# Filling slot 0 of a mixture of experts from the first six tiles of tokens, and running its first layer within the routing of the last tile

## The chip, the cores and the metric

The kernel runs on one core of one Trainium2 chip, as one program. The metric is the device time of one execution in microseconds (us). The core has TensorE (PE in the profile), VectorE (DVE), ScalarE (ACT), GpSimd (POOL) and SyncE (SP, which only issues DMAs here), each with its own queue of instructions, joined by semaphores written out by hand.

## The reference

A graph attention layer and a linear attention ("the mix") are added to x; the result is normalised and goes through eight experts, of which each token takes two:

```
xn = layernorm(x)
x  = x + gnn(xn, src, dst) + mix(xn)                 # x: 1250 x 1024
xf = rmsnorm(layernorm(x)) * ln_w
vals, idx = top_k(xf @ Wg + bg, 2);  w = softmax(vals)
for e in range(8):
    y = (silu(xf @ W1a[e] + b1a[e]) * (xf @ W1b[e] + b1b[e])) @ W2[e] + b2[e]
    out += w_e[:, None] * y                          # w_e: 0 for tokens that did not choose e
x = x + out
```

## The kernel before

The 1250 tokens are 10 tiles of 128 (`NT`). Each f32 factor is held as a high and a low f16 part, and one product is three matmuls: `split_mm` (L303) issues them as L307, L308 and L310. Copies of the low part are DVE's, of the high part ACT's.

**The mix and the routing.** `mix_body` on PE (L1202) runs over the tiles t. It issues six of eight steps of the mix of tile t, then `route_turn(t - 1)` (eight transposes, L1188), the last two steps, and `route(t - 1)` (logits, L1199). A step is six matmuls. Behind the mix, DVE adds x (`x2m`, L1687), takes the statistics, and ACT normalises (`xfm`, L884), which `route_turn` waits for. `top2` on DVE (L1655) turns logits into one-hot masks; `mask` and the running sums `before` of all tiles are what ranks are made of. `fconv_act`/`fconv_dve` split one chunk of the first expert's W1 per tile. `tiles` (L287) runs a body as t = 0, a loop, and a number of peeled turns.

**The order behind the last tile, on PE** (L1215 to L1283): 12 matmuls on zeros (`idle`, L973), `route_turn(9)`, `route(9)`, 6 of zeros, the ranks of all tokens (L1222 to L1224), 22 of zeros, 20 narrow matmuls that place token numbers into slots (L1229), 20 of zeros, 20 that place the gates (L1280), and the transposes of slot 0's rows (`turn_g(0)`, L1245). DVE works out ranks, positions and one-hot rows (`oh_row`, L1755) before the placing, and the gates' one-hots (`oh_gate`, L1773) behind it. POOL then gathers a slot's 128 rows of `xf` by an indirect DMA (`gather`, L655).

**The slots.** A slot is 128 tokens of one expert; an expert takes its tokens divided by 128, rounded up, and this input needs 23 slots. Per slot s, PE runs `turn_hid(s - 1)` (L1248), `turn_g(s + 1)` (L1236), the first layer `up(s)` (L1256, 48 matmuls) and the second layer of the slot before, `down(s - 1)` (L1268, 24 matmuls). DVE adds biases (L1809), multiplies by Silu (`hid`, L1813), makes the low parts of the transposes (`xgt_low`, `hidt_low`), adds into the output (`y_out`, L1797 and L1800), and converts weights (`econv_dve`, L362). Before slot 0 PE runs `up(0)` and `turn_g(1)` alone. Of each expert's twelve chunks of weights the first six are converted in the turn of the expert before (three ahead of the biases of its first slot, three behind), the other six behind its last slot.

**SP's queue.** `load_expert` (L457) loads twelve chunks of 512 KB, each when its staging buffer `est` has been converted. Ahead of it stand, in order: the last two tiles' stores, the first expert's four chunks of W2 (L505 to L507, each waiting for a conversion), and `load_biases(0, 0)`.

## Time and profile before

| | us |
|---|---|
| median of 3 runs | 1195.72 (1195.71 to 1196.56) |
| the profiled execution, its own time | 1196.99 |
| its span | 1195.2 |
| PE busy | 1157.2 (97%) |
| DVE busy | 797.6 (67%) |
| ACT busy | 378.2 (32%) |
| POOL busy | 184.4 (15%) |

Times in the views are us from the start of the span. A busy PE is not PE at its peak: its clock has two levels, and the granted clock of a stretch is given as a share of the full one.

### The profile page before, as it was taken

The page shows a single profiled execution, that of the slowest core. Times are in us where ns is not written, and L with a number is a line of the kernel's source. Part 1 is how long each engine was busy: PE and PEld are TensorE (multiplying, and loading weights), DVE is VectorE, ACT ScalarE, POOL GpSimd, SP SyncE. Part 2 cuts the span into 40 slices and gives each one's busy share as a digit, 9 for nine tenths or more (in the row PEclk, how much of TensorE's full clock was granted, in tenths as well). Part 3 has the DMA queues.
Part 4 walks back from the last instruction along what each step waited for, and adds up shares of the span by engine and source line. Part 5 has one row for each costly group of instructions (what it writes and reads, how often), then busy time and mean ns, then how long its engine had stood idle before and what let it go on. Part 6 is the DMA issues. An engine that isn't in the chain of part 4 may idle for free.

```text
span 1195.2 us, 19570 instructions
## 1 busy us (share of the span) xinstructions
PE 1157.2 (97%) x6581; PEld 614.4 (51%) x6582; DVE 797.6 (67%) x1382; ACT 378.2 (32%) x537; POOL 184.4 (15%) x182
## 2 busy tenths in 40 slices
PE   8999999999999999999999999889999999999994
PEld 4444565566555666654444555444555545554552
DVE  6875577647753778648896777757485674847543
ACT  5522223213222232223443332245152442524210
POOL 3500011001100111100002121011222222212211
PEclk9999999999999999999999999889999999999998
DMA  7301154213431334314345464289774956646321
GB/s 261 119 27 53 36 114 105 69 61 85 106 87 46 123 129 135 127 59 116 93 111 153 163 205 143 84 279 386 245 261 147 337 176 250 249 169 224 118 70 50
DMA packets 106445, 172.48 MB, mean 144 GB/s; under 512 B 52346, under 2 KB 53162, under 8 KB 106384
## 3 DMA queue, kind: packets, MB, share of 16 engines
q1 hardware_dynamic: 49648, 113.19, 27.3%
q0 software_dynamic: 13984, 48.00, 12.1%
q10 hardware_dynamic: 42752, 10.49, 4.8%
q8 instruction: 36, 0.59, 0.2%
q14 instruction: 25, 0.20, 0.1%
HBM read 128.76 MB, written 34.22 MB: 136 GB/s over the span
## 4 chain that ended last, share of the span: by engine, by line
PE 88%; DVE 4%; DMA 3%; ACT 2%; issue 2%; ACTq 1%; DVEq 0%; SPq 0%; POOL 0%; POOLq 0%
PE ps L307 27%; PE ps L310 26%; PE ps L308 26%; PE ps L1051 2%; PE ps L1245 2%; PE ps L973 1%; DMA x_in<-in_x 1%; PE ps L1253 1%; PE ps L1188 1%; DMA eb<-in_b 1%; DVE stats L1352 1%; ACTq L772 1%; ACT w L320 1%; DVE kmax L1568 0%; PE ps L1003 0%
## 5 line engine op out<-in xcount | busy, mean ns | idle before, releaser
L307 PE MATMUL ps<-w,xt 128*128 128x512 f16 x480 | 182.5, 380 | 1.6 <-DVE q_s L1636 1.0
L308 PE MATMUL ps<-w,xt 128*128 128x512 f16 x480 | 182.3, 380 | 0.0
L310 PE MATMUL ps<-w,xt 128*128 128x512 f16 x480 | 182.2, 380 | 0.0
L307 PE MATMUL ps<-ew,xgt 128*128 128x512 f16 x368 | 140.2, 381 | 1.8 <-DVE xgt L1787 1.8
L308 PE MATMUL ps<-ew,xgt 128*128 128x512 f16 x368 | 140.0, 380 | 0.0
L310 PE MATMUL ps<-ew,xgt 128*128 128x512 f16 x368 | 109.9, 380 | 0.0
L307 PE MATMUL ps<-h,adj 128*128 128x342 f16 x300 | 88.9, 308 | 0.0
L308 PE MATMUL ps<-h,adj 128*128 128x342 f16 x300 | 88.7, 307 | 0.0
L1809 DVE SCALAR_TENSOR_TENSOR ga<-ps,eb 128x512 f32<-128x512 f32 x23 | 15.8, 687 | 103.3 <-PE ps L310 100.8
L310 PEld LDWEIGHTS ps<-w,xt 128*128 (+1 forms) x480 | 47.0, 98 | 56.9 <-issue 0.6
L307 PEld LDWEIGHTS ps<-w,xt 128*128 (+1 forms) x480 | 47.0, 98 | 54.9 <-issue 3.0
L308 PEld LDWEIGHTS ps<-w,xt 128*128 (+1 forms) x480 | 47.0, 98 | 51.2 <-issue 0.3
L922 ACT ACTIVATE ga<-ga 128x512 f32<-128x512 f32 x23 | 14.5, 630 | 186.0 <-DVE ga L1809 186.0
L667 POOL DMA_INDIRECT out<-acc,slot_out x23 | 34.3, 1493 | 242.5 <-DVE acc L1800 227.5
L307 PE MATMUL ps<-ew,hidt 128*128 128x512 f16 x184 | 69.7, 379 | 1.8 <-DVE hidt L1792 1.8
L308 PE MATMUL ps<-ew,hidt 128*128 128x512 f16 x184 | 69.7, 379 | 0.0
L362 DVE SCALAR_TENSOR_TENSOR ew<-est,lnw_up,ew 128x1024 f16<-128x1024 f32 x56 | 69.1, 1278 | 0.7 <-ACT ew L356 0.3
L599 POOL DMA_DIRECT2D cnt_scratch<-cnt_sb x27 | 20.9, 773 | 293.1 <-ACT cnt_sb L758 293.1
L307 PE MATMUL ps<-xt,w 128*128 128x512 f16 (+1 forms) x192 | 65.2, 339 | 0.0
L308 PE MATMUL ps<-xt,w 128*128 128x512 f16 (+1 forms) x192 | 60.9, 339 | 0.0
L356 ACT ACTIVATE ew<-est,lnw_up 128x1024 f16<-128x1024 f32 x56 | 60.8, 1140 | 0.0
L308 PE MATMUL ps<-m,qt 128*128 128x512 f16 x160 | 60.6, 379 | 0.0
(289 smaller groups left out, 2173.8 us busy)
## 6 DMA issues: line engine op xcount, KB each, us to landing
est<-in_W1a SPq DMA_DIRECT2D x64, 256.0 KB, 4.4
est<-in_W1b SPq DMA_DIRECT2D x64, 256.0 KB, 5.5
est<-in_W SPq DMA_DIRECT2D x32, 512.0 KB
stage<-in_wqkv SPq DMA_DIRECT2D x48, 256.0 KB, 2.7
cnt<-cnt_scratch POOLq DMA_DIRECT2D x10, 640.0 KB, 5.2
cnt_scratch<-cnt_sb POOLq DMA_DIRECT2D x26, 240.0 KB, 2.7
x_in<-in_x SPq DMA_DIRECT2D x10, 512.0 KB, 4.2
x<-in_x SPq DMA_DIRECT2D x10, 512.0 KB, 3.2
```

The lines of the kernel that those rows point to most:

```text
L307: pe.matmul(o, lhs[0], rhs[n][0], start=first, stop=False, skip_group_check=True)
L308: pe.matmul(o, lhs[0], rhs[n][1], start=False, stop=False, skip_group_check=True)
L310: mm = pe.matmul(o, lhs[1], rhs[n][0], start=False, stop=last, skip_group_check=True)
L320: act.activation(w_sb[j % 2][0][:, ds(2 * i + u, 1), :], stage[u][:, :], ACT.Copy, scale=W_UP).then_inc(w_hi, 1)
L356: act.activation(ew[slot][0][:, c, :], est[s][:, :], ACT.Copy, scale=lnw_up[:, c:c + 1] if c < KD else W_UP).then_inc(ew_hi, 1)
L362: dve.scalar_tensor_tensor(ew[slot][1][:, c, :], est[s][:, :], lnw_up[:, c:c + 1] if c < KD else W_UP, ew[slot][0][:, c, :], ALU.mult, ALU ...
L599: pool.dma_start(cnt_block(PACK * b, n), cnt_sb[b % 2][:, 0:n, :]).then_inc(cnt_st[b % 2], 16)
L667: pool.indirect_dma_start(out=out, out_offset=bass.IndirectOffsetOnAxis(ap=slot_out[:, s:s + 1], axis=0), in_=acc[:, :], in_offset=None, b ...
L922: act.activation(ga[:, :], ga[:, :], ACT.Silu).then_inc(silu_done, 1)
L1051: mm = pe.matmul(ps[:, 7, j * COLS:(j + 1) * COLS], lhs_w[r][:, q, :], rhs_w[r][:, q, :], start=(j == 0 and q == 0), stop=(q == GROUP - 1) ...
L1245: mm = pe.transpose(ps[:, b, k * P:(k + 1) * P], (xg_second if isinstance(s, int) and s == 1 else xg)[:, (4 * b + k) * P:(4 * b + k + 1) * ...
L1809: dve.scalar_tensor_tensor(g[:, :], ps[:, 2 + b, :], 1.0 / (F_UP * W_UP), eb[slot][:, b * F:(b + 1) * F], ALU.mult, ALU.add).then_inc(ab_d ...
```

## The change

- In the seventh mix turn (t = 7) the ranks of expert 0's tokens within tiles 0 to 5 are worked out (`rank_first`, `ranks_first`), the first 128 of them placed (`place_first`), and their rows gathered (POOL, ahead of its last addition). If there are fewer than 128, later ranks are shifted, so that slot 0 counts as full.
- In the last mix turn, behind four steps, these rows are transposed (`turn_first`).
- `up_first`, slot 0's first layer, replaces the zeros around the last tile's routing: four steps, `route_turn(9)`, one step, `route(9)`, two steps, ranks, one step, 18 zeros. 22 zeros follow the placing.
- DVE does slot 0's bias additions (`gated`) ahead of the gates' chain and its `hidden` behind it. The gates' matmuls move behind `turn_g(1)`. ACT converts the first expert's W2 right behind the mix, DVE behind `hidt_low(0)`.
- SP loads two chunks of W2 ahead of the mix and two before its last stores; the biases then wait for no conversion.
- Three turns of the mix are peeled on DVE and ACT, where one was.

```diff
-    SLOTS = (TOPK * N + NE * (P - 1)) // P
+    SLOTS = (TOPK * N + P + NE * (P - 1)) // P
+    TE = 6
...
-                        sp.wait_ge(gate_mm, 1)
+                        sp.wait_ge(mix_done, NT)
...
+            def load_second(c):
+                sp.dma_start(est[c % 4][:, :], W2[0:1, (c - KD) * P:(c - KD + 1) * P, :]).then_inc(est_ld[c % 4], 32)
+
+            load_second(KD + 2)
+            load_second(KD + 3)
             with sp.Fori(0, NT // 2 - 1) as i:
                 for u in range(2):
                     load_first(2 * i + u, u)
                     mix_io(2 * i + u, u, i + 1, True)
-            for u in range(2):
-                mix_io(NT - 2 + u, u, NT // 2, False)
-            for c in range(KD, NC):
+            mix_io(NT - 2, 0, NT // 2, False)
+            for c in range(KD, KD + 2):
                 sp.wait_ge(ew_done, c + 3)
-                sp.dma_start(est[c % 4][:, :], W2[0:1, (c - KD) * P:(c - KD + 1) * P, :]).then_inc(est_ld[c % 4], 32)
+                load_second(c)
+            mix_io(NT - 1, 1, NT // 2, False)
...
-            for t in range(NT):
+            for t in range(NT - 1):
                 x_plus(t, t % 2)
-
+            for u in range(2):
+                pool.wait_ge(xf_st[u], 16 * (TE // 2 + 1))
+            pool.wait_ge(slots_ready, 1)
+            pool.indirect_dma_start(out=xg_second[:, :], out_offset=None, in_=xf_dram[0:TE * P, :],
+                                    in_offset=bass.IndirectOffsetOnAxis(ap=slot_early[:, 0:1], axis=0)).then_inc(xg_second_ld, 16)
+            x_plus(NT - 1, (NT - 1) % 2)
 
             for u in range(2):
                 pool.wait_ge(xf_st[u], 16 * (NT // 2 + 1))
                 pool.wait_ge(x2_st[u], 16 * (NT // 2 + 1))
-            pool.wait_ge(slots_ready, 1)
+            pool.wait_ge(slots_ready, 2)
...
             def gather(s):
-                if s > 1:
-                    pool.wait_ge(xg_mm, 2 if s == 2 else 2 * s)
+                if s != 2:
+                    pool.wait_ge(xg_mm, 2 * s)
                 pool.indirect_dma_start(out=(xg_second if s == 1 else xg)[:, :], out_offset=None, in_=xf_dram,
                                         in_offset=rows_at(s)).then_inc(xg_second_ld if s == 1 else xg_ld, 16)
...
-            gather(0)
             gather(1)
-            pool.wait_ge(slots_ready, 2)
+            pool.wait_ge(slots_ready, 3)
             used = pool.value_load(toti[0:1, 2, NE - 1:NE], min_val=NE, max_val=SLOTS)
             gather(2)
...
+            def first_high():
+                for b in range(2):
+                    act.wait_ge(xg_mm, b + 1)
+                    act.activation(xgt_first[0][:, 4 * b:4 * b + 4, :], ps[:, b, :].rearrange("p (k n) -> p k n", k=4), ACT.Copy,
+                                   scale=F_UP).then_inc(xgt_hi, 1)
...
+                if isinstance(t, int) and t == NT - 2:
+                    first_high()
...
-            tiles(act, mix_act)
+            tiles(act, mix_act, 3)
+            for c in range(KD, NC):
+                econv_act(act, 0, 0, c)
             act.wait_ge(wd_ready, 1)
             act.activation(wexp[:, :], wdiff[:, :], ACT.Exp).then_inc(we_ready, 1)
...
-            xgt_high(0)
-            for c in range(KD, NC):
-                econv_act(act, 0, 0, c)
...
-                mix(t, u, slice(0, KD - 2))
+                if isinstance(t, int) and t == NT - 1:
+                    mix(t, u, slice(0, 4))
+                    turn_first()
+                    mix(t, u, slice(4, KD - 2))
+                else:
+                    mix(t, u, slice(0, KD - 2))
                 if isinstance(t, int) and t == 0:
                     pe.wait_ge(g_free, G_BASE[J_Q + 1] + NT + 2)
+                if isinstance(t, int) and t == TE + 1:
+                    rank_first()
                 if not (isinstance(t, int) and t == 0):
                     route_turn(t - 1, 1 - u)
                 mix(t, u, slice(KD - 2, KD))
                 if not (isinstance(t, int) and t == 0):
                     route(t - 1)
+                if isinstance(t, int) and t == TE + 1:
+                    place_first()
+
+            def rank_first():
+
+                pe.wait_ge(mask_ready, 1)
+                pe.matmul(ps[:, 7, 300:300 + TE], tri[:, :], mask[:, 0:TE, 0], start=True, stop=False, skip_group_check=True)
+                pe.matmul(ps[:, 7, 300:300 + TE], ones_b[:, :], before[:, 0:TE, 0], start=False, stop=True, skip_group_check=True)
+                pe.matmul(ps[:, 7, 308:309], ones_b[:, :], before[:, TE, 0:1], start=True, stop=True, skip_group_check=True).then_inc(rank_mm, 1)
+
+            def place_first():
+                pe.wait_ge(place_ready, 1)
+                for t in range(TE):
+                    mm = pe.matmul(ps[:, 7, 312:313], oh_early[:, t, :], tok_early[:, t:t + 1], start=(t == 0), stop=(t == TE - 1), skip_group_check=True)
+                mm.then_inc(place_mm, 1)
+
+            def turn_first():
+                pe.wait_ge(xg_second_ld, 16)
+                pe.wait_ge(x2_ready, NT + 1)
+                for b in range(2):
+                    for k in range(4):
+                        mm = pe.transpose(ps[:, b, k * P:(k + 1) * P], xg_second[:, (4 * b + k) * P:(4 * b + k + 1) * P], ident[:, :])
+                    mm.then_inc(xg_mm, 1)
+
+            def up_first(part):
+
+                if part.start == 0:
+                    pe.wait_ge(ew_done, KD + 4)
+                    pe.wait_ge(xgt_done, 2)
+                for k in range(KD)[part]:
+                    mm = split_mm(pe, [ps[:, b, :] for b in range(2)], [xgt_first[p][:, k, :] for p in range(2)],
+                                  [[ew[0][p][:, k, b * HALF:(b + 1) * HALF] for p in range(2)] for b in range(2)], k == 0, k == KD - 1)
+                if part.stop == KD:
+                    mm.then_inc(g1_done, 1)
 
             tiles(pe, mix_body, 3)
-            pe.wait_ge(x2_ready, NT + 1)
-            idle(12, 0)
+            up_first(slice(0, 4))
             route_turn(NT - 1, 1)
+            up_first(slice(4, 5))
             route(NT - 1)
-
-            idle(6, 0)
-            pe.wait_ge(mask_ready, 1)
+            up_first(slice(5, 7))
+
+            pe.wait_ge(mask_ready, 2)
...
-            idle(22, 0)
+            up_first(slice(7, KD))
+            pe.wait_ge(x2_ready, NT + 2)
+            idle(18, 2)
 
             for q in range(TOPK * NT):
-                pe.wait_ge(place_ready, q + 1)
+                pe.wait_ge(place_ready, q + 2)
                 mm = pe.matmul(ps[:, 7, 256:256 + SLOTS + 1], oh_row[:, q, :], oh_tile[:, q, :], start=(q == 0), stop=(q == TOPK * NT - 1),
                                skip_group_check=True)
             mm.then_inc(place_mm, 1)
-            idle(20, 0)
+            idle(22, 2)
 
             s_reg = pe.alloc_register("pe_slot")
 
             def turn_g(s):
...
-                    pe.wait_ge(xg_second_ld, 16)
+                    pe.wait_ge(xg_second_ld, 32)
+                    pe.wait_ge(ab_done, 2)
                 else:
-                    pe.wait_ge(xg_ld, 16 * (1 if isinstance(s, int) else s))
-                if not (isinstance(s, int) and s == 0):
+                    pe.wait_ge(xg_ld, 16 * (s - 1))
                     pe.wait_ge(xgt_done, 2 * s)
...
-            pe.wait_ge(ohg_ready, 1)
...
-            turn_g(0)
...
-                    pe.wait_ge(ew_done, KD + 4)
-                    up(0, slot)
-                    turn_g(1)
...
+            turn_g(1)
+            pe.wait_ge(ohg_ready, 1)
+            for q in range(TOPK * NT):
+                mm = pe.matmul(ps[:, 7, 0:PARTS * (SLOTS + 1)], oh_row[:, q, :], oh_gate[:, q, :, :].rearrange("p a s -> p (a s)"), start=(q == 0),
+                               stop=(q == TOPK * NT - 1), skip_group_check=True)
+            mm.then_inc(gate_mm, 1)
             expert_pe(0, 0, first=True)
...
+            def ranks_first():
+
+                dve.tensor_tensor(tok_early[:, :], mask[:, 0:TE, 0], tok[:, 0:TE], ALU.mult)
+                dve.wait_ge(rank_mm, 1)
+                rank_link(dve.tensor_copy(rank_early[:, :], ps[:, 7, 300:300 + TE]))
+                rank_link(dve.tensor_scalar(short[:, :], ps[:, 7, 308:309], -1.0, float(P), ALU.mult, ALU.add))
+                for t in range(TE):
+                    ins = dve.tensor_scalar(oh_early[:, t, :], iota_n[:, 0:P], rank_early[:, t:t + 1], None, ALU.is_equal)
+                ins.then_inc(place_ready, 1)
+                rank_link(dve.tensor_scalar(tot_add[:, 0:1], short[:, :], 0.0, float(P - 1), ALU.max, ALU.add))
+                rank_link(dve.tensor_scalar(rank_add[:, TE:NT, 0], ones_f[:, 0:NT - TE], short[:, 0:1], 0.0, ALU.mult, ALU.max))
+
+            def first_low():
+                for b in range(2):
+                    dve.wait_ge(xgt_hi, b + 1)
+                    dve.scalar_tensor_tensor(xgt_first[1][:, 4 * b:4 * b + 4, :], ps[:, b, :].rearrange("p (k n) -> p k n", k=4), F_UP,
+                                             xgt_first[0][:, 4 * b:4 * b + 4, :], ALU.mult, ALU.subtract).then_inc(xgt_done, 1)
+
             def mix(t, u, i, s):
                 n = turns(t, u, i, s)
+                if isinstance(t, int) and t == TE + 1:
+                    dve.sem_inc(mask_ready, 1)
+                    ranks_first()
+                if isinstance(t, int) and t == NT - 1:
+                    first_low()
                 if not (isinstance(t, int) and t == 0):
                     xf_low(t - 1)
                 dve.wait_ge(mix_done, t + 1)
                 dve.wait_ge(xp_ready, t + 1)
                 dve.wait_ge(x2_st[u], 16 * n)
                 dve.scalar_tensor_tensor(x2m[u][:, :], banks(2 * u, 2), 1.0 / (Q_UP * M_UP), x1m[u][:, :], ALU.mult, ALU.add).then_inc(x2_ready, 1)
+                if isinstance(t, int) and t == TE + 1:
+                    dve.wait_ge(place_mm, 1)
+                    dve.tensor_scalar(slot_early[:, :], ps[:, 7, 312:313], float(NP), float(TE * P - 1), ALU.add, ALU.min).then_inc(slots_ready, 1)
...
-            tiles(dve, mix)
+            tiles(dve, mix, 3)
...
+            def gated(s, slot, bank):
+                dve.wait_ge(g1_done, s + 1)
+                for b, g in enumerate((ga, gb)):
+                    dve.scalar_tensor_tensor(g[:, :], ps[:, bank + b, :], 1.0 / (F_UP * W_UP), eb[slot][:, b * F:(b + 1) * F],
+                                             ALU.mult, ALU.add).then_inc(ab_done, 1)
+
+            def hidden(s):
+                dve.wait_ge(silu_done, s + 1)
+                dve.wait_ge(ab_done, 2 * s + 2)
+                dve.scalar_tensor_tensor(hid[:, :], ga[:, :], G_UP, gb[:, :], ALU.mult, ALU.mult).then_inc(hid_ready, 1)
...
-            dve.tensor_copy(rank[:, :, :], ps[:, 7, 0:NT * NE].rearrange("p (t e) -> p t e", e=NE))
-            link(dve.tensor_scalar(tot[:, 0, :], ps[:, 7, 128:128 + NE], float(P - 1), None, ALU.add))
+            dve.wait_ge(rank_mm, 2)
+            dve.tensor_tensor(rank[:, :, :], ps[:, 7, 0:NT * NE].rearrange("p (t e) -> p t e", e=NE), rank_add[:, :, :], ALU.add)
+            link(dve.tensor_tensor(tot[:, 0, :], ps[:, 7, 128:128 + NE], tot_add[:, :], ALU.add))
...
+            for u in range(2):
+                dve.wait_ge(x2_st[u], 16 * (NT // 2 + 1))
+                dve.wait_ge(xf_st[u], 16 * (NT // 2 + 1))
+            dve.wait_ge(eb_ld[0], 48)
+            gated(0, 0, 0)
...
+            hidden(0)
...
+                if not very_first:
+                    gated(s, slot, 2)
+                    hidden(s)
                 xgt_low(s + 1)
                 if very_first:
                     hidt_low(s)
...
+                    for c in range(KD, NC):
+                        econv_dve(dve, 0, 0, c)
+                    gates()
...
-            dve.wait_ge(gate_mm, 1)
...
-            xgt_low(0)
-            for c in range(KD, NC):
-                econv_dve(dve, 0, 0, c)
```

## Rows read from the trace of the kernel before

**Rows 1.** the page, parts 1 and 4 and a row of 5

```profile
PE 1157.2 (97%) x6581; PEld 614.4 (51%) x6582; DVE 797.6 (67%) x1382; ACT 378.2 (32%) x537; POOL 184.4 (15%) x182
...
PE 88%; DVE 4%; DMA 3%; ACT 2%; issue 2%; ACTq 1%; DVEq 0%; SPq 0%; POOL 0%; POOLq 0%
...
L356 ACT ACTIVATE ew<-est,lnw_up 128x1024 f16<-128x1024 f32 x56 | 60.8, 1140 | 0.0
```

**Rows 2.** the chain that ended last: start, us, what

```profile
759.38 0.67 PE ps L1188 x4
...
774.88 6.01 PE ps L973 x20
780.89 0.77 PE ps L1280 x20
...
820.42 0.87 PE ps L1245 x8
...
837.27 0.87 PE ps L1245 x8
```

**Rows 3.** windows: busy by engine, granted clock, DMA share, GB/s

```profile
774.90:778.50 3.60, 3.60 (x10) 1.31 (x9) 3.28 (x15) 0.00 (x0) 2.10 (x2) 0.53 0.21 30
784.30:794.60 10.30, 10.23 (x48) 4.72 (x49) 4.81 (x4) 3.02 (x3) 0.00 (x0) 1.00 0.80 243
791.00:793.00 2.00, 2.00 (x11) 0.88 (x9) 1.58 (x2) 1.11 (x2) 0.00 (x0) 1.00 0.67 205
795.00:797.00 2.00, 0.76 (x7) 0.52 (x5) 0.64 (x2) 0.00 (x0) 0.00 (x0) 1.00 1.03 397
802.70:806.00 3.30, 3.30 (x10) 1.20 (x9) 3.28 (x3) 3.30 (x4) 2.43 (x2) 0.53 1.05 390
```

**Rows 4.** timeline of PE: start, us, what, count, idle before and its releaser

```profile
726.97 1.04 PE L1188 MATMUL ps<-ident,xfm 128*128 128x128 f32 x8
...
781.50 1.06 PE L1245 MATMUL ps<-ident,xg 128*128 128x128 f32 x8
...
802.79 0.63 PE L307 MATMUL ps<-ew,xgt 128*128 128x512 f16 x1
...
819.83 0.60 PE L1253 MATMUL ps<-ident,hid 128*128 128x128 f32 x4
```

**Rows 5.** timeline of DVE

```profile
728.47 0.16 DVE L1672 TENSOR_TENSOR before<-before,mask  x1 [0.16 <-DVE mask L1671]
...
764.62 0.16 DVE L1672 TENSOR_TENSOR before<-before,mask 128x8 bf16<-128x8 bf16 x1
...
771.29 3.34 DVE L1755 TENSOR_SCALAR oh_row<-iota_n,row_f 128x128 f16<-128x128 f16 x20
...
777.13 2.25 DVE L1773 TENSOR_TENSOR oh_gate<-oh_one,wpart 128x280 f16<-128x280 f16 x6
...
784.30 2.36 DVE L362 SCALAR_TENSOR_TENSOR ew<-est,ew 128x1024 f16<-128x1024 f32 x2
...
796.36 0.69 DVE L1809 SCALAR_TENSOR_TENSOR ga<-ps,eb 128x512 f32<-128x512 f32 x1 [2.49 <-DMA eb<-in_b]
...
801.68 0.69 DVE L1792 TENSOR_TENSOR hidt<-ps,hidt 128x512 f16<-128x512 f32 x1 [0.71 <-ACT hidt L911]
...
818.14 1.28 DVE L1797 SCALAR_TENSOR_TENSOR acc<-eb,gate,acc 128x1024 f32<-128x1024 f32 x1
```

**Rows 6.** timeline of POOL's and SP's DMA issues

```profile
776.00 1.04 POOL L658 DMA_INDIRECT xg<-xf_scratch,slot_sb  x1 [37.23 <-DVE slot_out L1759]
...
787.23 0.33 SPq L453 DMA_DIRECT2D eb<-in_b1a  x1
...
794.21 0.45 SPq L466 DMA_DIRECT2D est<-in_W1a  x1
```

**Rows 7.** DMAs of 740 to 860: issues, KB each, median us to landing

```profile
est<-in_W1b SPq DMA_DIRECT2D x22, 256.0 KB, 8.0
...
xg_second<-xf_scratch,slot_sb POOLq DMA_INDIRECT x1, 5.3
```

More of the change, by code:

```diff
@@ L137, in build @@
         toti = sb("toti", [P, 3, NE], I32)
+        rank_add = sb("rank_add", [P, NT, NE], F32)
+        tot_add = sb("tot_add", [P, NE], F32)
+        rank_early = sb("rank_early", [P, TE], F32)
+        tok_early = sb("tok_early", [P, TE], F16)
+        short = sb("short", [P, 1], F32)
+        slot_early = sb("slot_early", [P, 1], I32)
         posf = sb("posf", [P, TOPK, NT], F32)
@@ L206, in build @@
         xfm = [at(f"xfm{u}", 16 + 4 * u, [P, D], F32) for u in range(2)]
+        oh_early = at("oh_early", 184, [P, TE, P], F16)
+        xgt_first = [at(f"xgt_first{p}", 132 + 2 * p, [P, KD, P], F16) for p in range(2)]
         oh_row = at("oh_row", 88, [P, TOPK * NT, P], F16)
-        oh_tile = at("oh_tile", 126, [P, TOPK * NT, SLOTS + 1], F16)
+        oh_tile = at("oh_tile", 125.5, [P, TOPK * NT, SLOTS + 1], F16)
         xft = [at(f"xft{p}", 24 + 2 * p, [P, KD, P], F16) for p in range(2)]
@@ L1332, in _ @@
             dve.sem_inc(w_done, 2)
+            dve.memset(rank_add[:, :, :], 0.0)
+            dve.memset(tot_add[:, :], float(P - 1)).then_inc(dve_c0, 1)
+            dve.wait_ge(dve_c0, 1)
             def chain(s, per):
@@ L1778, in _ @@
             s_reg = dve.alloc_register("dve_slot")
-            dve.wait_ge(pos_ready, 1)
-            for u in range(2):
-                dve.wait_ge(x2_st[u], 16 * (NT // 2 + 1))
-                dve.wait_ge(xf_st[u], 16 * (NT // 2 + 1))
+            hidden(0)
             def xgt_low(s):
@@ L1800, in y_out, with gates @@
                 dve.scalar_tensor_tensor(acc[:, :], banks(4, 2), gate_up[:, ds(s, 1)], acc[:, :], ALU.mult, ALU.add).then_inc(sum_ready, 1)
+            def gates():
+                dve.wait_ge(gate_mm, 1)
+                sums = [ps[:, 7, q * (SLOTS + 1):(q + 1) * (SLOTS + 1)] for q in range(PARTS)]
+                link(dve.tensor_scalar(gate_sum[:, 0, :], sums[2], 1.0 / P_UP, None, ALU.mult))
+                link(dve.tensor_tensor(gate_sum[:, 1, :], gate_sum[:, 0, :], sums[1], ALU.add))
+                link(dve.scalar_tensor_tensor(gate_sum[:, 0, :], gate_sum[:, 1, :], 1.0 / P_UP, sums[0], ALU.mult, ALU.add))
+                dve.tensor_scalar(gate[:, :], gate_sum[:, 0, :], 1.0 / S_UP, None, ALU.mult)
+                link(dve.tensor_scalar(gate_up[:, :], gate_sum[:, 0, :], 1.0 / (S_UP * G_UP * W_UP), None, ALU.mult))
             def slot_dve(s, e, slot, other, convert, very_first=False):
@@ L1806, in slot_dve @@
                         econv_dve(dve, e + 1, 1 - slot, c)
-                dve.wait_ge(g1_done, s + 1)
-                for b, g in enumerate((ga, gb)):
-                    dve.scalar_tensor_tensor(g[:, :], ps[:, 2 + b, :], 1.0 / (F_UP * W_UP), eb[slot][:, b * F:(b + 1) * F],
-                                             ALU.mult, ALU.add).then_inc(ab_done, 1)
-                dve.wait_ge(silu_done, s + 1)
-                dve.wait_ge(ab_done, 2 * s + 2)
-                dve.scalar_tensor_tensor(hid[:, :], ga[:, :], G_UP, gb[:, :], ALU.mult, ALU.mult).then_inc(hid_ready, 1)
+                if not very_first:
+                    gated(s, slot, 2)
+                    hidden(s)
                 xgt_low(s + 1)
```

30 lines of the change are left out of this document (10 added, 20 removed).

## The prediction

> **What bounds the kernel now.** I read the page's busy shares first, then its chain that ended last: TensorE (PE) is busy 97% of the span and carries 88% of the chain [rows 1]. So a change pays only where PE's order of work is sparse or filled with matmuls on zeros. The chain in order of time shows where that is: from the turn of the last tile, 759.38 [rows 2], to the second slot's first layer, 802.79 [rows 4], PE's only long work is one first layer of 10.3 us [rows 3]; the rest is zeros, a few narrow matmuls and transposes, and waits. Behind that PE is dense again, one slot in 16.85 us (820.42 to 837.27) [rows 2]. The windows give the granted clock: 0.53 (near the 1.2 GHz level) behind the placing matmuls, 1.00 (2.4 GHz) in the first layer, and 0.53 again for the first 3 us of the second slot [rows 3]. Last I read the other queues around it. VectorE (DVE), SyncE (SP) and GpSimd (POOL) decide when slot data and weights are there [rows 5 to 7].
>
> All sums below are positions in the profiled execution, compared with its own positions. It had a span of 1195.2 us and took 1196.99 us; the median of the three runs is 1195.72 us. I take a difference of positions as a difference of the median. About 0.2% (2.4 us) is what a measurement of this kernel can tell from no change.
>
> **The change part by part.**
>
> *Ranks in the seventh tile's turn (t = 7).* PE now waits for mask_ready where it used to start route_turn(6), at 726.97 [rows 4]. DVE can post it only behind top2(5), whose last instruction ends at 728.47 + 0.16 = 728.63 [rows 5]. Handover and three narrow matmuls add some 0.5 us: the turn starts at 729.15, 2.2 us late, on PE's full stretch, with nothing to hide it. DVE then does some 12 small instructions ahead of xf_low(6), about 2 us (six of them one-hot rows at 3.34 / 20 = 0.17 us [rows 5]), while PE has the turn and two steps of the mix (3.5 us) to do. That is covered; uncovered it would cost up to 1 us. place_first is six narrow matmuls: 20 of another place go in 0.77 us [rows 2], so 0.3 us and 0.2 for the handover. Sum: +2.7 us. The bounds are +0.5 (the mask comes in time, because the peeled turns run without registers) and +4.
>
> *The gather.* The rows' numbers are there at about 735. POOL issued an earlier gather 1.0 us behind its numbers (placed 774.88 [rows 2], issued 776.00 [rows 6]) and a gather lands in 5.3 us [rows 7], so about 742. PE wants them after four steps of the last mix, at about 750. The last addition of a bias on POOL stands behind this issue, and DVE wants it only at the end of the last mix. Cost 0.
>
> *turn_first.* Eight transposes hold PE 0.9 us (0.87 [rows 2]). ScalarE's and DVE's copies fall beside the mix. +0.9. Mix and turns together: +3.6 us.
>
> *The first layer between the routing steps.* Its 48 matmuls take 10.3 us at the full clock [rows 3], a step of six 1.29 us. The last tile's mix ends, with the route behind it, 5.3 us ahead of its turn today (754.1); from there + 3.6 four steps (5.2 us) run to 762.9. xf_ready comes at 759.38 + 3.6 = 763.0 [rows 2], so they cost nothing. A fifth step fits before the route. Two more end at 768.8, when the last mask (764.62 + 0.16 [rows 5]) is there since 768.4: +0.4. From here the routing is 4.0 us late. The eighth step and 18 zeros lie beside DVE's ranks. The placing matmuls, behind which the next zeros began at 774.88 [rows 2], end at 778.9. The removed zeros were never a bound; DVE's and ScalarE's chain was.
>
> *What DVE gets ahead of the gates.* gated(0), two instructions, takes 1.3 us (twice the 0.69 at 796.36, less their overlap [rows 5]). The one-hot gates end at 777.13 + 2.25 = 779.38 [rows 5]; now 779.4 + 4.0 + 1.3 = 784.7, and hidden(0) at 785.4. PE's 22 zeros hide this: twenty took 6.0 us, half of it at the lower clock [rows 2, 3], so 22 end at 785.3. turn_g(1) ends at 786.2, the gate matmuls at 787.1. From one turn to a following first layer the kernel took from 781.50 [rows 4] to the start of the window of its matmuls at 784.3 [rows 3], 2.9 us with the turn's handover; so turn_g(2) starts at 785.3 + 2.9 = 788.2, and the second slot's first layer at 789.1. It began at 802.79 [rows 4]: **13.7 us earlier**. In this lie the 10.3 us of the first layer, and the wait for the biases that ended at 796.36 [rows 5], less the 4.0 above.
>
> *Biases.* Today they are issued from 787.23, because SP waits for conversions [rows 6], and DVE starts when the last has landed, 796.36 [rows 5]: 9.1 us. Now only the last logits are ahead of them: issue at about 766.8, landed by 775.9. DVE wants them at 779.2. Hidden by 3 us; beyond that each us costs one.
>
> *The weights of the second expert.* Here the gain is partly given back. Their first four loads wait on SP, in order, for the four conversions of W2, which now stand behind hidt_low(0) on DVE. That ends some 2.3 us behind the start of turn_hid(0), as 801.68 + 0.69 stood to 799.9 [rows 5], so at 789.4; the conversions end at 789.4 + 4 x 1.18 (2.36 for two [rows 5]) = 794.1. So the fourth load is issued at about 794.2. It was 794.21 before [rows 6]. PE is 13.7 us earlier and the weights are not. The sixth chunk follows some 2.6 us behind the fourth, 797. W1b's loads land in 8.0 us in the crowded stretch [rows 7]; I take 6.5, 803.5, as the queue is emptier (4.5 to 10 for the bounds). ScalarE's copy (1.1 [rows 1]) and DVE's (1.2) bring it to 805.8, and only then does DVE's order reach gated(1); Silu and hidden(1) end 2.2 us on, 808.0. PE, at 17.04 us for its slot with the slow start as before (802.79 to 819.83 [rows 4]), would be there at 789.1 + 17.0 = 806.1. Stall 1.9 us; then xgt_low(2) is 1.3 us behind while a turn_hid takes 0.45: +0.8. In the next slot DVE has y_out (2 x 1.28), hidt_low (0.69) [rows 5], six conversions of the second expert and three of the third: 14.2 us from 809.3, and hidden at 825.7. PE is there at 825.6. The turn behind waits another 0.8. Sum given back 3.5 us. After this slot the order has two slots without conversions and DVE catches up.
>
> A byte count gives the same place: six chunks and the two gathers that now fall among them are 4.2 MB; the loads ran at 205 GB/s while conversions paced them and at 397 GB/s when queued [rows 3], which ends at 802 to 804. The Trainium skill, page "DMA: Bandwidth & Descriptors", section "Where 436 GB/s comes from", says that for HBM to SBUF the HBM side binds at about 358 GB/s per core. The trace does not agree: it shows 390 to 397. By the page's figure the sixth chunk would be some 0.8 us later, and so would the slot.
>
> **Sum.** -13.7 + 3.5 = -10.2 us. 1195.72 - 10.2 = 1185.5 us. The number of slots stays 23: the reference's own routing sends 143 of the tokens 0 to 767 to expert 0 (227 in all), so slot 0 is full.
>
> **The rivals.**
> - *Weights in time.* If the sixth chunk lands at 801 or earlier, PE never waits for gated(1): the whole 13.7 us stays, 1182.0. For it: the loads have the DMA engines to themselves until 795. Against: their issue is paced by DVE.
> - *Weights late.* They land 10 us behind their issue, with two gathers among them: 807, and hidden(1) at 811.5, another 3.5 us: 1189.0. For it: the DMA engines are full from 795 on [rows 3]. It turns into no measurable change if the chunk is later than 811.
> - *Slower, by the same queue.* The stall has to pass the gain and 2.4 us more, which it does if the sixth chunk lands after 816. The 4.2 MB from 791 on would then have run at under 168 GB/s. Each us later costs one; at 820 the time is 1202. The lowest row is 205 GB/s [rows 3], so this needs a contention between gathers and loads that the trace doesn't show.
> - *One slot more.* Were slot 0 short of 128 by over 29 (227 + 29 = 256), expert 0 would need three slots: 16.85 - 10.2, 1202.4. The 143 speak against it.
> - *The change doesn't do what it says:* biases late at gated(0). The turn of the first slot would still be early, but its sums late: with the 13 us that they would have to be late for no gain, they would land at 792, 25 us behind their issue. I give it nothing of its own.
>
> **How the numbers follow.** Forecast 0.45, its own range 1183.8 to 1187.5 (t = 7 at its bounds, the landing 2 us either way). Weights in time 0.22. Late but faster 0.24, late with no change left 0.03. Slower by the queue 0.04, by a slot 0.02. Faster 0.91, same 0.03, slower 0.06. The range takes in the first rival with t = 7 cheap and the second: 1181.0 to 1190.5, outside which lie 0.06 and 0.03 and the tails of the others.
>
> **What would show it.** The turn of tile 6 starting 2.2 us behind its mix. The last mix ending 3.6 us later. No zeros between the route of the last tile and its ranks, the clock at 1.00 there. The biases landed before their addition. The second slot's first layer about 13.7 us earlier, and then one wait of some 2 us before the transposes of its hidden rows, ended by DVE's hid, with DVE's idle time ended by ScalarE's ew and that by the loads. The prediction is wrong if this wait is missing or over 5 us, if the last mix is later by over 6 us, or if there are 24 slots.

## The result, and the profile after

The changed kernel takes 1193.24 us (median of 14 runs, 1190.99 to 1196.71); the kernel before took 1196.11 us beside it (14 runs). The ratio is 0.9973, 95% interval [0.9966, 0.9981]: 3.2 us gained, 2.3 to 4.1. The profiled executions agree: spans of 1191.2 and 1195.2 us. The forecast was 10.2 us, with a range of 1181.0 to 1190.5 us. So the sign was right, and the time lies outside the range, above it.

I read the trace of after in the order of the prediction's steps. First PE: the new instructions, then the start of every slot up to the point where the slots follow each other densely again. The columns are those of [rows 4].

```profile
728.38 0.18 PE L1251 MATMUL ps<-mask,tri 128*128 128x6 bf16 x1 [1.78 <-DVEq L1771]
...
728.49 1.07 PE L1213 MATMUL ps<-ident,xfm 128*128 128x128 f32 x8
...
777.29 6.54 PE L998 MATMUL ps<-zero_h 128*128 128x512 f16 x22
783.67 1.04 PE L1313 MATMUL ps<-ident,xg_second 128*128 128x128 f32 x8
784.55 0.99 PE L1369 MATMUL ps<-oh_gate,oh_row 128*128 128x87 f16 x20
...
787.28 0.38 PE L316 MATMUL ps<-ew,xgt 128*128 128x512 f16 x1
...
807.81 1.03 PE L1321 MATMUL ps<-ident,hid 128*128 128x128 f32 x4 [4.83 <-DVE hid L1824]
...
830.13 0.66 PE L1321 MATMUL ps<-ident,hid 128*128 128x128 f32 x4 [3.41 <-DVE hid L1824]
...
849.40 0.60 PE L1321 MATMUL ps<-ident,hid 128*128 128x128 f32 x4
```

Read the starts against the kernel before. The second slot's first layer comes at 787.28, where it was 802.79 [rows 4]: 15.5 us earlier. The next transposes of hidden rows come at 807.81 instead of 819.83 [rows 4]: 12.0 earlier. Those after at 830.13, one slot of 16.85 us behind 819.83 before: 6.5 earlier. Then 849.40, two slots behind: 4.1 earlier. From there on nothing more is lost; 4.0 us is what the spans differ by. So the whole gain was made by 787, and three quarters of it was given back between 803 and 849, at two waits of PE. Both name DVE's hidden rows.

DVE in that stretch, columns as in [rows 5]:

```profile
777.78 0.69 DVE L1818 SCALAR_TENSOR_TENSOR ga<-ps,eb 128x512 f32<-128x512 f32 x1
...
787.78 4.62 DVE L371 SCALAR_TENSOR_TENSOR ew<-est,ew 128x1024 f16<-128x1024 f32 x4
...
798.90 6.68 DVE L371 SCALAR_TENSOR_TENSOR ew<-est,lnw_up,ew 128x1024 f16<-128x1024 f32 x5 [2.63 <-ACT ew L365]
...
806.99 0.69 DVE L1824 SCALAR_TENSOR_TENSOR hid<-ga,gb 128x512 f32<-128x512 f32 x1 [0.20 <-ACT ga L950]
...
824.24 3.68 DVE L371 SCALAR_TENSOR_TENSOR ew<-est,lnw_up,ew 128x1024 f16<-128x1024 f32 x3 [5.22 <-DMA eb<-in_b]
...
829.31 0.69 DVE L1824 SCALAR_TENSOR_TENSOR hid<-ga,gb 128x512 f32<-128x512 f32 x1 [0.20 <-ACT ga L950]
```

The first sum of the biases no longer waits (2.49 us for DMA in [rows 5]). The first stall is DVE idle for ScalarE's copies of the weights (2.63 us in the row of 798.90). The second is another thing: DVE idle 5.22 us for a DMA of eb, the *biases of the second expert*, ahead of three conversions. ScalarE and SP show what stands behind each:

```profile
797.72 1.15 ACT L365 ACTIVATE ew<-est,lnw_up 128x1024 f16<-128x1024 f32 x1 [2.84 <-DMA est<-in_W1b]
...
803.12 1.15 ACT L365 ACTIVATE ew<-est,lnw_up 128x1024 f16<-128x1024 f32 x1 [0.21 <-DMA est<-in_W1b]
```

```profile
765.74 0.34 SPq L462 DMA_DIRECT2D eb<-in_b1a  x1
...
792.43 0.35 SPq L475 DMA_DIRECT2D est<-in_W1a  x1
...
809.27 0.45 SPq L476 DMA_DIRECT2D est<-in_W1b  x1
...
810.95 1.15 SPq L464 DMA_DIRECT2D eb<-in_b  x1
```

The fourth load of W1 is issued at 792.43 (794.21 before [rows 6]), hardly earlier than before the change. The second expert's last bias load is issued at 810.95, behind the third expert's sixth chunk on SP, and DVE's wait for it ends at 824.24: 13.3 us. Before the change it was issued at 815.51 and DVE did not wait for it, since it asked later. What the DMA engines do meanwhile is in the windows, which have the columns of [rows 3]:

```profile
774.00:777.40 3.40, 3.24 (x21) 1.97 (x22) 3.19 (x20) 0.00 (x0) 0.00 (x0) 0.97 0.00 0
777.40:780.80 3.40, 3.40 (x10) 1.16 (x8) 3.03 (x13) 1.91 (x2) 1.91 (x2) 0.52 0.21 24
780.80:784.00 3.20, 3.20 (x18) 1.63 (x16) 3.08 (x8) 0.00 (x0) 0.00 (x0) 1.00 0.78 282
...
788.00:800.00 12.00, 12.00 (x57) 5.42 (x56) 7.52 (x11) 3.21 (x3) 2.64 (x2) 1.00 0.88 310
800.00:810.00 10.00, 5.09 (x23) 2.88 (x22) 9.54 (x11) 6.41 (x9) 0.00 (x0) 0.90 1.04 399
810.00:824.00 14.00, 14.00 (x66) 6.61 (x65) 8.88 (x9) 8.46 (x9) 4.72 (x3) 0.95 1.05 395
...
830.00:834.00 4.00, 3.40 (x16) 2.22 (x17) 3.97 (x6) 3.75 (x5) 0.00 (x0) 0.73 1.03 394
834.00:850.00 16.00, 16.00 (x75) 7.46 (x74) 7.15 (x9) 1.60 (x3) 3.73 (x3) 0.96 0.82 292
```

From 774.0 to 777.4 the DMA engines move nothing, and from 777.4 to 780.8 next to nothing. From 800 to 834 they run at some 395 GB/s. Loads that could use the gap wait on SP for conversions.

### The profile page after: what moved, and what is told of

The parts are those of the page before. It is cut to its first block, busy times and chain, and to the rows that moved or that the text cites. A ratio compares the mean times of both kernels' runs of the same rounds, so it can differ in the third digit from the quotient of the medians.

```text
span 1191.2 us, 19499 instructions
## 1 busy us (share of the span) xinstructions
PE 1149.6 (97%) x6570; PEld 611.1 (51%) x6571; DVE 800.6 (67%) x1396; ACT 378.6 (32%) x537; POOL 183.8 (15%) x182
## 4 chain that ended last, share of the span: by engine, by line
PE 84%; DVE 5%; DMA 4%; issue 3%; ACT 2%; SPq 1%; ACTq 1%; DVEq 0%; POOL 0%; POOLq 0%
PE ps L316 25%; PE ps L319 25%; PE ps L317 25%; PE ps L1076 2%; PE ps L1313 2%; DMA eb<-in_b 1%; DMA cnt<-cnt_scratch 1%; PE ps L1321 1%; PE ps L1213 1%; DVE stats L1419 1%; DMA est<-in_W1b 1%; DVE ew L371 1%; ACTq L790 1%; PE ps L998 1%; ACT w L329 1%
## 5 line engine op out<-in xcount | busy, mean ns | idle before, releaser
L316 PE MATMUL ps<-ew,xgt 128*128 128x512 f16 x352 | 134.3, 381 | 0.0
L317 PE MATMUL ps<-ew,xgt 128*128 128x512 f16 x352 | 134.0, 381 | 0.0
L319 PE MATMUL ps<-ew,xgt 128*128 128x512 f16 x352 | 105.2, 380 | 0.0
L365 ACT ACTIVATE ew<-est,lnw_up 128x1024 f16<-128x1024 f32 x56 | 61.4, 1141 | 10.2 <-DMA est<-in_W1b 10.2
```

Source lines behind the costliest of these rows:

```text
L316: pe.matmul(o, lhs[0], rhs[n][0], start=first, stop=False, skip_group_check=True)
L317: pe.matmul(o, lhs[0], rhs[n][1], start=False, stop=False, skip_group_check=True)
L319: mm = pe.matmul(o, lhs[1], rhs[n][0], start=False, stop=last, skip_group_check=True)
L365: act.activation(ew[slot][0][:, c, :], est[s][:, :], ACT.Copy, scale=lnw_up[:, c:c + 1] if c < KD else W_UP).then_inc(ew_hi, 1)
```

## The experiments

Three things had to be told apart: whether the second expert's biases are the missed step, what the late weights cost by themselves, and whether low clock behind the waits is a loss of its own. A fourth question was why DVE's 1.55 us instruction delays the mask in the seventh turn. All ratios are against the kernel before, on the same chip (its median 1197.24 us in 23 runs for the early biases, the turned buffers, the zeros and the three rewritten instructions; 1197.17 in 7 for the rest).

**Second expert's biases loaded early.** On SP, behind the first expert's biases; the first turn of the loop over experts is written out to skip them there.

```diff
-                    if c == FIRST - 1 and not first:
+                    if c == FIRST - 1 and not first and not (isinstance(e, int) and e == 2):
...
             load_biases(0, 0)
+            load_biases(1, 1)
             load_expert(1, 1)
-            with sp.Fori(1, NE // 2) as j:
+            load_expert(2, 0)
+            load_expert(3, 1)
+            with sp.Fori(2, NE // 2) as j:
...
```

> The changed kernel, with one thing moved: SP loads the second expert's biases right behind the first's, ahead of all its weights, instead of behind the third expert's sixth chunk. In the changed kernel DVE stood from 819.0 to 824.2 waiting for these biases before it converted three chunks and added slot 2's biases. Theory A (two separate late arrivals, first the second expert's weights, then its biases): DVE goes on at 819.0, the sums of slot 2 are there when PE has ended the second layer of slot 1, PE's wait of 3.4 us and the one of 0.5 us behind it go, the wait of 4.8 us before slot 1's transposed hidden rows stays: 4 to 6 us faster than the changed kernel (ratio to the kernel before 0.9935 or less). Theory B (the weights hold both places, and the biases were only last by a little): the wait stays with the weights as its end, under 1.5 us faster.

Measured: 1187.25 us, ratio 0.9925 [0.991, 0.994], span 1185.4, so 5.8 us less than the changed kernel's. DVE's wait for biases is gone:

```profile
813.83 4.62 DVE L371 SCALAR_TENSOR_TENSOR ew<-est,ew 128x1024 f16<-128x1024 f32 x4
818.37 3.67 DVE L371 SCALAR_TENSOR_TENSOR ew<-est,lnw_up,ew 128x1024 f16<-128x1024 f32 x3
...
823.43 0.69 DVE L1827 SCALAR_TENSOR_TENSOR hid<-ga,gb 128x512 f32<-128x512 f32 x1 [0.20 <-ACT ga L953]
```

On PE the transposes for these rows come at 826.69 without a wait and the next at 843.54, one slot of 16.85 us later, against 849.40: 5.9 us. The first stall is still there:

```profile
807.24 1.11 PE L1324 MATMUL ps<-ident,hid 128*128 128x128 f32 x4 [4.49 <-DVE hid L1827]
```

The missed step is shown, and it is worth 5.8 us of span. The slot behind the first stall takes 19.45 us here (807.24 to 826.69), 2.6 more than the dense 16.85. No wait on DVE makes it so long, since the hidden rows are ready at 824.1 (823.43 + 0.69); the granted clock from 806 to 812 is 0.50.

DVE's wait for the biases stands in its order ahead of three conversions that do not read them. With the wait behind them the sums of slot 2 would have come at about 824.2 and not 827.83; this is an estimate from the rows of the changed kernel (824.24, with the 3.68 us of conversions done in the idle 5.22 us), and 3.6 us is more than the 3.41 us that PE lost there. No run tests it.

**The second expert's W1 does not wait for conversions.** The twelve staging buffers are used in an order turned by four, so that W1's eight chunks go where nothing is left to convert, and W2's four wait instead.

```diff
-                    if first and c == 4:
+                    if first and c == 0:
                         sp.wait_ge(mix_done, NT)
...
+                    b = (c + 4) % NC
...
-                        sp.dma_start(est[c][:, 0:HALF], W1a[...]).then_inc(est_ld[c], 16)
+                        sp.dma_start(est[b][:, 0:HALF], W1a[...]).then_inc(est_ld[b], 16)
```

> The changed kernel with the staging buffers of experts 1 to 7 rotated by four, so that the second expert's eight chunks of W1 go into buffers that are free since the mix ended, and only its W2 waits for the first expert's four conversions. Biases as in the changed kernel. Theory A: the W1 chunks land by 785, DVE's six conversions run without a wait from 793.2 to 801, the sums of slot 1 are there at about 803, where PE gets at 802.8: the 4.8 us wait falls to under 1 us. The biases of the second expert follow its conversions and are issued some 5 us earlier on an emptier queue, so the second wait falls to some 1.5 us, which is DVE's own work. 8 to 11 us faster than the changed kernel, ratio 0.988 to 0.991. Theory B (the lost time is in the DMA engines' total load, whichever the order): the transfers push each other, the loads of the third expert come late instead, under 4 us faster.

Measured: 1182.33 us, ratio 0.9879 [0.9863, 0.9895], span 1181.2. That is 10.0 us of span less than the changed kernel's, within the 8 to 11 expected. Both stalls on hidden rows are gone. The biases kept their place in SP's order, and were issued at 803.62 instead of 809.90 because SP no longer waits so late. A new wait came ahead of the second slot, for its gather:

```profile
776.21 4.91 PE L1002 MATMUL ps<-zero_h 128*128 128x512 f16 x22
784.62 1.97 PE L1317 MATMUL ps<-ident,xg_second 128*128 128x128 f32 x8 [3.49 <-DMA xg_second<-xf_scratch,slot_sb]
787.78 0.63 PE L1325 MATMUL ps<-ident,hid 128*128 128x128 f32 x4
...
804.69 0.65 PE L1325 MATMUL ps<-ident,hid 128*128 128x128 f32 x4
```

The gather was issued at 777.48 and PE had it some 7.1 us later, where [rows 7] has 5.3 us. The window shows the loads beside it:

```profile
776.00:780.00 4.00, 4.00 (x21) 1.88 (x21) 3.40 (x15) 1.91 (x2) 1.92 (x2) 1.00 1.05 386
```

**Both, and the loads split.** The first combines the two edits above. The second has the turned buffers and leaves the second expert's biases where they were; it issues three chunks of W1 right behind the last stores of the mix, the other five behind the first expert's biases, so that the queue is emptier when the gather comes.

```diff
             mix_io(NT - 1, 1, NT // 2, False)
+            load_expert(1, 1, range(0, 3))
...
             load_biases(0, 0)
-            load_expert(1, 1)
+            load_expert(1, 1, range(3, NC))
```

> The rotated staging buffers (second expert's W1 loaded at 767 to 776) and the early biases of the second expert together. With the weights early, the biases were issued at 803.6 and no wait on them is left, so by theory A the biases add nothing: the same as the rotated buffers alone, ratio 0.987 to 0.990. But 1 MB more goes ahead of the gather at 777.5, which PE waited 3.5 us for: up to 2.5 us slower than the rotated buffers alone.

Measured: 1184.1 us, ratio 0.9892 [0.9873, 0.9911], span 1182.6. With early weights the early biases bring nothing more; the interval overlaps that of the turned buffers alone. The wait for the gather is 3.81 us, and PE waits once more, 0.82 us at 841.19, for the gather of the sixth slot's rows.

> The rotated buffers, with the first three chunks issued right behind the last stores (762) and the other five behind the first biases. The 4 MB end some 4 us earlier than in the rotated kernel, so that the second slot's gather, issued at 777.5, meets a nearly empty queue: PE's wait of 3.5 us on it falls to under 1 us, the second slot's first layer starts at 787.1 again (789.1 in the rotated one). 1 to 2.5 us faster than it, ratio 0.986 to 0.988. If the biases of the first expert come late by it (needed at 777.5), the gates' chain shifts, and the gain is lost.

Measured: 1181.68 us, ratio 0.987 [0.9854, 0.9887], span 1179.3, the lowest median of all. It beats the kernel before by 15.5 us and the changed one by 11.9 in spans. Its interval overlaps that of the turned buffers alone (0.9863 to 0.9895), so the times do not show that it is faster than they are, as was expected by 1 to 2.5 us; the spans differ by 1.9. PE:

```profile
776.65 7.28 PE L1003 MATMUL ps<-zero_h 128*128 128x512 f16 x22
783.77 1.04 PE L1318 MATMUL ps<-ident,xg_second 128*128 128x128 f32 x8
...
802.92 0.60 PE L1326 MATMUL ps<-ident,hid 128*128 128x128 f32 x4
803.96 1.09 PE L1318 MATMUL ps<-ident,xg 128*128 128x128 f32 x8 [0.45 <-DVE xgt L1901]
...
820.43 0.60 PE L1326 MATMUL ps<-ident,hid 128*128 128x128 f32 x4
...
837.45 0.60 PE L1326 MATMUL ps<-ident,hid 128*128 128x128 f32 x4
```

The wait for the gather is gone, and all that is left of the waits is 0.45 us. Two things took it away. The gather, issued at 777.93, lands in 4.3 us, where it took 7.1 with the turned buffers alone. And the same 22 zeros take 7.28 us here (granted clock 0.50 from 776 to 780) and 4.91 there (1.00): PE now spends on them most of the time in which it stood waiting. So the first layer of the second slot starts only 1.7 us earlier than with the turned buffers alone (787.38 and 789.12). The row 837.45 answers to 853.52 of the kernel before (819.83 [rows 4] and two slots of 16.85): 16.1 us earlier, as much as was gained by 787 and a little more, since this slot starts at the full clock where it had 0.53 [rows 3].

**Zeros in the place of the waits.** 22 matmuls on zeros behind the first slot's second layer and 15 behind the second's, where PE stands idle in the changed kernel. They only fill.

```diff
                     down(s - 1, 1 - slot, e - 1)
+                    if isinstance(e, int) and e == 1:
+                        idle(15, 6)
...
                         down(s - 1, slot, e)
+                        if first:
+                            idle(22, 6)
```

> The changed kernel with matmuls on zeros in PE's two waits: 22 behind the second layer of slot 0 and 15 behind that of slot 1. Theory A (the waits are DVE's, and the lower clock behind them costs some 2 us more): the hidden rows come as late as before, but the first layers behind the waits run at the full clock: 1 to 2.5 us faster. Theory C (the clock is most of the loss): over 4 us faster. If the zeros only fill the queue, 0 to 1 us slower.

Measured: 1195.06 us, ratio 0.9981 [0.997, 0.9992], span 1192.9. The interval overlaps the changed kernel's, where 1 to 2.5 us of gain were expected. The granted clock from 800 to 824 went from 0.90 and 0.95 to 1.00, and the hidden rows still came at 806.42 and 829.16 (806.99 and 829.31):

```profile
800.00:810.00 10.00, 9.53 (x50) 4.82 (x49) 9.46 (x11) 6.97 (x9) 0.00 (x0) 1.00 1.04 398
810.00:824.00 14.00, 14.00 (x67) 6.34 (x66) 8.45 (x8) 7.51 (x8) 4.72 (x3) 1.00 1.05 396
...
830.00:834.00 4.00, 3.53 (x16) 2.27 (x17) 3.98 (x5) 3.60 (x5) 0.00 (x0) 0.70 1.03 389
```

So in the changed kernel the low clock behind the first wait costs nothing: what it takes, PE would wait for the second hidden rows anyway. Two slots on, the transposes come at 849.25, where they came at 849.40. Where the second wait is gone, as with the early biases, the low clock does count: there it is the 2.6 us of the slot of 19.45 us. Behind the second wait the clock stayed low (0.70), with 1.75 us of idle time left there; what that piece costs by itself this kernel does not tell. Its span is 1.7 us longer than the changed kernel's, but not by the zeros: the last store and gather of the output take 4.42 and 5.00 us in this execution, and 3.39 and 4.10 in the other.

**DVE's 1.55 us instruction.** It is wdiff, the difference of the two best logits, a 128x1 TENSOR_TENSOR. The rival cause is the price of register addresses in the loop's turns, which the prediction's lower bound for this turn rests on. In the traces it ends when the addition on POOL beside it ends, 726.63 and 726.61 in the changed kernel:

```profile
724.23 2.38 POOL L644 TENSOR_TENSOR x1m<-x1m,bproj_b 128x1024 f32<-128x1024 f32 x1 [9.26 <-DMA x1m<-x_scratch]
...
725.08 1.55 DVE L1730 TENSOR_TENSOR wdiff<-top 128x1 f32 x1
```

First the three instructions with two tensor inputs (wdiff, mask, before; one is shown) were written in another form, then wdiff alone with its second operand as a scalar per partition.

```diff
-                dve.tensor_tensor(wdiff[:, ds(t, 1)], top8[:, 1:2], top8[:, 0:1], ALU.subtract)
+                dve.scalar_tensor_tensor(wdiff[:, ds(t, 1)], top8[:, 1:2], 1.0, top8[:, 0:1], ALU.mult, ALU.subtract)
```

> The changed kernel with three small TENSOR_TENSOR of each tile's top-2 choice on DVE (the difference of the top two, mask, before) written as SCALAR_TENSOR_TENSOR of the same result. In both traces the first of them takes 1.55 us in the mix instead of 0.16 and ends in the very moment when POOL's addition of a bias (TENSOR_TENSOR) ends. Theory A: a TENSOR_TENSOR of DVE waits for a running one of POOL, the other form doesn't; the mask for the early ranks comes 1.4 us earlier, PE's wait of 1.8 us before them falls to 0.4 us, the kernel is at the wait for the second expert's weights as late as before, since that is held by DMA and DVE (the gates' chain moves with it, so the loads too): 0.5 to 1.5 us faster. Theory B: the 1.55 us is the price of register addresses in the loop; nothing changes, within 0.5 us.

Measured: 1193.14 us, ratio 0.9967 [0.9957, 0.9978], span 1191.2, no different from the changed kernel. That is what was expected if registers are the cause, but the trace speaks against them. The instruction still takes 1.55 us (725.15 to 726.70), and POOL's addition runs from 724.24 to 726.68. The peeled turn behind it, which uses no register here, shows the same against a POOL addition from 737.79 to 740.13:

```profile
738.11 2.04 DVE L1730 SCALAR_TENSOR_TENSOR wdiff<-top 128x1 f32<-128x1 f32 x1
```

That strikes out registers as the cause, and the choice between these two forms makes no difference either.

```diff
-                dve.tensor_tensor(wdiff[:, ds(t, 1)], top8[:, 1:2], top8[:, 0:1], ALU.subtract)
+                dve.tensor_scalar(wdiff[:, ds(t, 1)], top8[:, 1:2], top8[:, 0:1], None, ALU.subtract)
```

> The changed kernel with only the difference of the top two logits (the first of the small operations) written as TENSOR_SCALAR with the second logit as the per-partition scalar, so that it reads one tensor. As SCALAR_TENSOR_TENSOR it had still ended with POOL's addition (1.55 us). Theory A2 (a DVE operation that reads two tensors from SBUF waits for a running TENSOR_TENSOR of POOL): it takes 0.16 us; the next one with two tensors (the mask) then waits instead, and the early ranks' matmuls start about 0.5 to 1 us earlier than at 2.0 us behind PE's arrival. Theory B (something else at this place): again 1.55 us, ending with POOL's.

One run, 1193.13 us; span 1191.6. POOL's addition runs from 723.23 to 725.63, and DVE shows:

```profile
724.11 0.21 DVE L1730 TENSOR_SCALAR wdiff<-top 128x1 f32 x1
724.24 0.08 DVE L1731 MATCH_VALUE_LOAD idx<-top,lg 128x8 f32 x1
724.31 0.16 DVE L1731 FIND_INDEX8 idx<-top,lg 128x8 uint32<-128x8 f32 x1
724.51 1.16 DVE L1732 CAST idxf<-idx 128x8 f32<-128x8 uint32 x1
```

The wait moved two instructions on, not to the mask as expected but to a cast that otherwise takes 0.17 us, and ends again with POOL's addition (725.67 and 725.63). PE's stall in this turn went from 1.78 to 1.44 us. So it is a wait for the end of POOL's instruction, and some instructions of DVE meet it (TENSOR_TENSOR, SCALAR_TENSOR_TENSOR and CAST here) while others pass (MAX8, FIND_INDEX8, TENSOR_SCALAR with 128x1). The Trainium skill, page "SBUF — State Buffer", section "Who interferes with whom", says that DVE and GpSimd share one pair of ports under an exclusive lock that is held for the whole instruction, and that DVE takes it with two SBUF inputs or in a two-port mode, which a cast can enter. These traces agree, with 1.55, 2.04 and 1.16 us.

**Everything together.** Split loads, early biases and wdiff as TENSOR_SCALAR in one kernel.

> The split loads, the early biases of the second expert behind them, and the TENSOR_SCALAR form in one kernel. If the form brings the mask earlier, 0.5 to 1 us faster than the split loads alone; if the biases' 1 MB reaches the gather, up to 1.5 us slower. Ratio 0.985 to 0.988.

Measured: 1183.99 us, ratio 0.9884 [0.9868, 0.9901], span 1182.9. It is not better than the split loads alone; the intervals overlap. With a median 2.3 us above theirs it is also slower than expected (at most 1.5). The 3.6 us of span can be divided by PE's rows, against those of the split loads:

- 1.2 us lie ahead of the stretch (placing matmuls at 774.70 and 773.52).
- 1.3 us come at the gather, which takes 7.1 us again and is waited for (0.93 us), with the bias loads now among the weights': the first layer behind it starts at 789.89, not 787.38, 2.5 us later.
- 1.1 us come three slots on, at the gather of the sixth slot's rows, for which the split loads alone did not wait; behind it the transposes stand at 857.90, where they stood at 854.30.

```profile
841.43 1.09 PE L1321 MATMUL ps<-ident,xg 128*128 128x128 f32 x8 [0.85 <-DMA xg<-xf_scratch,slot_sb]
```

The kernel with turned buffers and early biases has the same second wait (0.82 us), and the two kernels with early weights alone do not. That gather takes 9.8 and 9.7 us to land in the two with early biases, and 8.3 in the two without. So beside early weights the early biases cost about 1 us there.

## Why the prediction was right and where it failed

- **The seventh turn: right in size.** PE's stall 1.78 us, the turn 2.1 us late once the 0.5 us by which this trace is ahead there are taken off; forecast 2.2. The reason for the lower bound (the mask comes in time in a peeled turn, because it has no registers) was wrong twice: the 1.55 us belong to POOL's addition, peeled or not, and this mask is made in the last turn of the loop, not in a peeled one.
- **Early gather and its transposes: right.** POOL issued it at 734.38 (forecast 735), PE took it at 749.51 without waiting.
- **Mix and routing: smaller than forecast.** The last tile's turn started 2.6 us later (762.02 against 759.38 [rows 2]; 3.1 with the 0.5), forecast 3.6. The ranks started at 767.69, forecast 768.8; the placing ended at 777.4, forecast 778.9.
- **Biases of the first expert: right.** Issued at 765.74 (forecast 766.8) and never waited for.
- **Second slot's first layer: right mechanism, 1.8 us mis-sized.** 787.28, forecast 789.1; 15.5 us earlier, not 13.7. The 22 zeros began 1.5 us before their forecast place, and that went through to the first layer.
- **The second expert's weights: the mechanism and the place right, the stall too small.** The fourth load was issued at 792.43 (forecast 794.2), the sixth chunk was there at 803.1, when ScalarE took it (forecast 803.5), and the hidden rows ended at 806.99 + 0.69 = 807.7 (forecast 808.0). (The forecast's 2.3 us from the start of `turn_hid(0)` to the end of `hidt_low(0)` are a slip: 801.68 + 0.69 less 799.9 is 2.5. Measured were 2.0, 785.86 to 787.87.) The stall was 4.83 us, not 1.9: PE was there at 803.0, not 806.1. Of these 3.1 us, 1.8 are the earlier start, and the rest is the slot's length, 15.7 us and not 17.04. I had carried over the low clock of the slot's start [rows 3], but what stands ahead of it is now dense, and its window shows 1.00.
- **Behind the stall: too small.** The forecast gave the slot behind the stall 0.8 us more than 16.85 and no low clock. It took 18.9 us (807.81 to 826.72, where PE's second wait begins), 2.1 more, with a clock of 0.72 from 806 to 812. Here the second wait hides this; with the early biases it is 2.6 us.
- **The next slot: the failed step.** "In the next slot DVE has y_out (2 x 1.28), hidt_low (0.69), six conversions of the second expert and three of the third: 14.2 us from 809.3, and hidden at 825.7." That counted DVE's work and not its waits. The three conversions come behind a wait for the second expert's biases, which SP issues behind the third expert's sixth chunk and which took 13.3 us to be seen in a full queue. Measured: hidden rows ended at 829.31 + 0.69 = 830.0. The wait was 5.2 us on DVE; PE lost 3.41 us at the transposes, and the slot behind them took 19.27 us instead of 16.85 (0.46 of it a wait for xgt, the rest at a granted clock of 0.73 and 0.96). "After this slot the order has two slots without conversions and DVE catches up" held, but one slot too late.
- **The sum.** Given back: 15.5 - 4.0 = 11.5 us, forecast 3.5. With the missed wait taken away by itself the span is 1185.4, where 1195.2 - 10.2 = 1185.0 was forecast. That this comes so close is chance, as errors cancel in it. With the early biases the first layer is 15.7 us earlier (787.05), not 13.7, and 5.8 us of it are given back, not 3.5: 4.49 of stall and 2.6 of low clock, less 1.3 by which the slot ahead of them is shorter than before.
- **The rivals.** "Weights in time" did not happen, and the turned buffers show what it is worth: 1182.33 us, against 1182.0 in the rival. That they agree is partly chance: with the wait for the gather the first layer came at 789.12, as forecast (789.1), where without it 787.4 was possible. "Weights late" gave a time nearer to the truth (1189.0) for a reason that is not the one found: the sixth chunk was there at 803.1 (forecast 803.5), not at 807. "The same queue" had the right place and the wrong load: I asked of the weights alone how late they may be. There were 23 slots.

The prediction named a wait of over 5 us as a sign that it is wrong. The wait at that place was 4.8 us; the sign that mattered, a second wait one slot later, I had not listed.

## What to carry to other kernels

When an engine's work is moved earlier by 15 us, list every transfer that is issued in the order of another engine's progress, biases and small tables as well as weights, and ask of each where it was issued, how long it takes in a full queue, and how early it is now wanted; a load that had slack before shows no wait in the old trace. Count waits of an engine, not only its work, when its next due time is forecast. Loads freed from that order should go where the DMA engines are idle, but the queue should be let down again where a gather on the critical path is issued: it landed in 7.1 us among the loads and in 4.3 where they had been issued earlier, and the first layer behind it started 1.7 us earlier. A wait that vanishes is not time gained: of the 3.49 us, 2.4 turned into slower zeros.

## What was not expected of the hardware

- A load of broadcast biases (512 KB) was seen by DVE 13.3 us behind its issue while the queue ran at 395 GB/s; in the kernel before, with 205 to 397 GB/s [rows 3], it was there 8.3 us behind its issue (788.08 to 796.36). From the first issue of the set it is 14.3 us (809.90 to 824.24) against 9.1.
- A DVE instruction on 128x1 values took 1.55, 2.04 and 2.32 us, and a cast of 128x8 1.16 us, each ending within 0.05 us of a 2.3 to 2.4 us addition on POOL. Without it they take 0.2 us.
- 22 zeros took 6.54 us, half of it at a granted clock of 0.52 (near the 1.2 GHz level), right behind placing matmuls at 0.97. In the kernel with split loads the same stretch (776 to 780) shows 0.50, and with the turned buffers 1.00, with the same instructions; what decides between the two is open.
